# Moving the queries of batches 1 to 3 of a cross attention to another PSUM bank

### What is the reference?

```python
x = _layernorm(x + _L0_attn_ref(x, ...))             # 16 heads, two softmaxes each
x = _layernorm(x + _L0_xattn_ref(x, ctx_768, ...))   # one head, the cross attention of the change
x = _layernorm(x + _L0_ffn_ref(x, ...))              # 8 experts, one per token
x = _layernorm(x + _L1_attn_ref(x, ...))             # 16 heads, causal
x = _layernorm(x + _L1_xattn_ref(x, ctx_768, ...))   # 16 heads
x = _layernorm(x + _L1_ffn_ref(x, ...))              # 16 experts, four per token
```

```python
query = jnp.einsum('bqi,ih->bqh', image_features, Wq) + bq
key = jnp.einsum('bkt,th->bkh', text_features, Wk) + bk
value = jnp.einsum('bkt,th->bkh', text_features, Wv) + bv
scores = jnp.einsum('bqh,bkh->bqk', query, key) * scale
weights = jax.nn.softmax(scores, axis=-1)
attended = jnp.einsum('bqk,bkh->bqh', weights, value)
...
hidden = jax.nn.gelu(jnp.einsum('ecd,edf->ecf', expert_in, w1))
expert_out = jnp.einsum('ecf,efd->ecd', hidden, w2)
```

### What does the change do?

The queries of part 1 are written to bank 1 in place of bank 0, and the wait of TensorE ahead of `up0(0)` for their copy is gone. The two groups of `keep_busy` that name `B_QUERIES[1]` follow to bank 1. `scores_b(1)` keeps its own wait for the copy (`b_qc` 2).

```diff
 BANK_KEYS, BANK_VALUES = (2, 3), (0, 1)
-B_QUERIES, B_SCORES, B_WEIGHTS = (4, 0, 7), (7, 5, 5), (5, 3, 7)
+B_QUERIES, B_SCORES, B_WEIGHTS = (4, 1, 7), (7, 5, 5), (5, 3, 7)
 B_OUTPUTS = ((0, 1, 6), (1, 4, 4), (4, 6, 6), (6, B, 4))
...
             pe.wait_ge(ln_xT, nth(1, 0))
             mm(bank(BANK_OWN_LOGITS)[:, 0:E0], xTown, rw0[:], start=True, stop=True).then_inc(f_own, 1)
-            pe.wait_ge(b_qc, 2)
             up0(0)
             pe.wait_ge(a_added, 3)
             scores_b(1)
```

### What did one profiled run look like?

One profiled execution on the slowest core, in us unless ns is written; L12 is line 12 of the kernel. 1 busy time (PEld: TensorE's weight loads), 2 busy tenths in 40 slices (PEclk: granted clock), 3 DMA queues, 4 the chain that ended last, 5 costly groups with the idle time before them and its releaser, 6 DMA issues.

```text
span 197.9 us, 5077 instructions; the slowest of 8 cores (196.7 to 197.9 us)
## 1 busy us (share of the span) xinstructions
PE 177.9 (90%) x2059; PEld 122.7 (62%) x2059; DVE 116.0 (59%) x264; ACT 105.1 (53%) x178; POOL 79.1 (40%) x138
## 2 busy tenths in 40 slices
PE   2998989999999999999999879999998899999990
PEld 1343655665565555556766767999534577869980
DVE  0266887484758474858677654847383247325442
ACT  3037477767575858585636357443403219438630
POOL 7139445778686644646673421220200110015001
PEclk9999999999999999999999999999999999999996
DMA  5743320000000000035455699899600000000000
GB/s 106 176 124 70 102 58 3 0 5 0 5 3 2 3 0 3 3 104 160 136 155 144 147 188 18 154 342 358 278 3 0 0 3 0 0 2 3 0 2 15
DMA packets 9528, 14.24 MB, mean 72 GB/s; under 512 B 2864, under 2 KB 6272, under 8 KB 9248
## 3 DMA queue, kind: packets, MB, share of 16 engines
q1 hardware_dynamic: 9504, 13.91, 28.5%
HBM read 13.84 MB, written 0.07 MB: 70 GB/s over the span
## 4 chain that ended last, share of the span: by engine, by line
PE 68%; DVE 14%; ACT 10%; issue 3%; DMA 2%; POOL 1%; POOLq 0%; SPq 0%; DVEq 0%; ACTq 0%
ACT probs L1084 7%; PE ps L578 7%; PE ps L659 5%; PE ps L690 5%; PE ps L601 5%; DVE negm L1358 5%; PE ps L633 5%; PE ps L619 5%; PE ps L1046 4%; PE ps L1056 3%; PE ps L868 3%; PE ps L860 3%; PE ps L647 3%; PE ps L637 2%; PE ps L735 2%
## 5 line engine op out<-in xcount | busy, mean ns | idle before, releaser
L1084 ACT ACTIVATE probs<-ps 128x1024 f32<-128x1024 f32 (+3 forms) x40 | 36.3, 950 | 24.4 <-PE ps L637 15.0
L1358 DVE TENSOR_REDUCE negm<-ps 128x8 f32<-128x1024 f32 x32 | 37.2, 1206 | 4.6 <-PE ps L619 4.3
L578 PE MATMUL ps<-onesb 128*128 128x512 bf16 x99 | 29.2, 386 | 1.4 <-POOL mhalf L396 1.0
L1368 DVE STREAM_TRANSPOSE outT<-ps 128x512 f32<-128x512 f32 x16 | 11.5, 717 | 19.1 <-PE ps L659 19.1
L553 POOL TENSOR_SCALAR rstd<-mv 128x1 f32<-128x1 f32 x4 | 0.9, 224 | 54.2 <-DVE mv L1315 54.2
L659 PE MATMUL ps<-probs,vs 128*32 128x128 f32 x512 | 18.7, 277 | 0.0
L659 PEld LDWEIGHTS ps<-probs,vs 128*32 128x32 f32 x512 | 12.6, 109 | 6.6 <-issue 6.5
L578 PEld LDWEIGHTS ps<-onesb 128*128 128x128 bf16 x99 | 8.8, 99 | 10.3 <-issue 3.1
L619 PEld LDWEIGHTS ps<-kstack,qstack 32*128 32x128 f32 x256 | 8.9, 185 | 8.3 <-issue 8.3
L633 PEld LDWEIGHTS ps<-qstack,kstack 32*128 32x128 f32 x256 | 9.0, 185 | 6.6 <-issue 5.6
L619 PE MATMUL ps<-kstack,qstack 32*128 32x128 f32 x256 | 10.7, 281 | 2.6 <-ACT probs L1084 1.7
(11 more groups left out here) (232 smaller groups left out, 362.0 us busy)
## 6 DMA issues: line engine op xcount, KB each, us to landing
experts<-in_w1a SPq DMA_DIRECT2D x8, 256.0 KB, 3.3
experts<-in_w2a SPq DMA_DIRECT2D x8, 256.0 KB, 3.7
w1b<-in_w1b SPq DMA_DIRECT2D x1, 2048.0 KB, 20.5
w2b<-in_w2b SPq DMA_DIRECT2D x1, 2048.0 KB, 19.9
xT<-in_xT SPq DMA_DIRECT2D x2, 256.0 KB, 3.7
wproj<-in_wproj SPq DMA_DIRECT2D x16, 32.0 KB, 2.2
xres<-in_x SPq DMA_DIRECT2D x1, 512.0 KB, 4.1
wqE<-in_wqE SPq DMA_DIRECT2D x1, 512.0 KB, 12.8
```

What stands on the lines that cost most here:

```text
L578: mm(bank(at), onesb[:], fill, start=True, stop=True)
L1084: return nc.scalar.activation(o, i, f, **kw)
L1358: reduce(negm[:, n % 2, 8 * h:8 * h + 8], pair_of(use.first_bank("s", n, h)), AX.X, ALU.max, negate=True).then_inc(a_max, 1)
L1368: nc.vector.transpose(outT[:, v % 2].rearrange("p a b -> p (a b)"), bank(BANK_V)).then_inc(a_tr, 1)
```

### What were the times without the change?

| | |
|---|---|
| median of 3 runs | 199.64 us (199.17 to 199.73) |
| the profiled execution: its time, the span of its slowest core | 199.73 us, 197.9 us |
| spans of the 8 cores in it | 196.7 to 197.9 us |
| TensorE busy | 177.9 us (90%) |
| VectorE busy | 116.0 us (59%) |
| ScalarE busy | 105.1 us (53%) |
| GpSimd busy | 79.1 us (40%) |
| chain that ended last | PE 68%, DVE 14%, ACT 10%, issue 3%, DMA 2% |
| granted clock of core 2, mean | 0.992 |

### What was expected?

The prediction took the chain from query copy through first expert product and scores to the layer norm as the bound: 0.55 us idle plus 0.1 of weight load, less 0.05, gives 0.6 us, so 199.0 us, range 198.6 to 199.5.

### Faster or slower?

New time over old: 0.9971, so close to no change.

The changed kernel takes 199.34 us in the median beside 199.96 us of the kernel before, 22 executions of each. The ratio is 0.9971, with a 95% interval of 0.9958 to 0.9984: faster by 0.58 us, between 0.32 and 0.84.

The account below looks back on a forecast made before the run.

Parts of the forecast that it names:

- the two likeliest outcomes: Whole kernel: faster by over 0.3%, chance 0.50, or within 0.3%, chance 0.44; slower by over 0.3% got 0.06.
- The idle term: TensorE ahead of the first expert product: 0.55 us of waiting for ScalarE's query copy, 112.76 to 113.31 us, goes.
- The allowance: Behind the removed wait: 0.05 us taken off the 0.65 us sum for what a later wait may swallow.
- weight term: Start of the first expert product: no uncovered weight load, an estimated 0.1 us of the 0.27 between 1.16 and 0.89.
- The room behind it: Layer norm after part 1's row maxima: rstd from GpSimd at 114.60 us, so it can come 1.0 us earlier.
- the stage lies on the path: Query copy, product, scores, row maxima and layer norm form the chain of waits; the shift should reach the end.
- The way to the other side: Shifted work meets another granted clock or collides on VectorE with GpSimd's work: 200.3 us; slower by over 0.3% got 0.06.

### Why was the prediction right, and by how much its sum was short?

The prediction was 199.0 us in place of 199.64, a gain of 0.6 us, with a range of 198.6 to 199.5. Measured were 199.34 us and a gain of 0.58 us (0.32 to 0.84) in the times, and 0.71 us in the traces of the stage. The time itself lies 0.34 us above the forecast mostly because the kernel before, over 22 executions, measured 199.96 us and not the 199.64 of its first three. In per cent the gain is 0.29 (0.16 to 0.42), so the times don't settle on which side of 0.3% it lies, the line between the two likeliest outcomes that I had named.

**The main cause.** TensorE was held ahead of the first expert product until ScalarE had copied the queries of batches 1 to 3 out of the PSUM bank that the product needs, and this lay on the path to the end. With the queries in another bank and the wait gone, the product begins 0.88 us after the start of the query projection in place of 1.56, the row maxima of the scores at 2.71 us in place of 3.42, and the last layer norm of the kernel at 82.75 us in place of 83.46, on every core. With the queries moved to bank 1 but the wait left in, the last layer norm came at 83.47 us: the gain is that of the wait, and the bank alone is worth nothing.

**The size.** I counted the 0.55 us that TensorE was idle and 0.1 us for a weight load that would no longer be uncovered. The idle term is what the trace of before shows: the own logits (L881) end at 112.76 us and the product starts at 113.31. The second was too small: the product started 0.68 us earlier, not 0.55, because in the changed kernel it starts while the own logits are still running (they end at 113.01 us, the product starts at 112.88), and from its start to that of the scores it took 0.97 us in place of 1.00. Together 0.55 + 0.13 + 0.03 = 0.71 us. In the chain of waits the same 0.16 us shows as the price of the product, 1.16 us after an idle wait and 0.99 us now. I had taken 0.1 us out of the 0.27 between 1.16 and the 0.89 us that it costs behind full matmuls; it gave 0.16. With six fills of ones in front the product took just 0.89, behind the small logits it takes 0.99. That the difference is the covered weight load is my reading of these starts and prices; no run tested the load by itself.

The Trainium skill, "TensorE: Matmul & The Clock Gate", section "Step-by-step: what each phase is for", says that TensorE pulls weight loads ahead of matmuls in flight, if the row groups do not conflict or the load goes to the background weight buffer, while the matmuls keep their order. The traces agree in the pulling ahead: each weight load of this product takes 0.19 us, yet the eight matmuls of a streaming product take 0.89 us, 0.11 each, and the product's first load starts at 112.85 us, before the logits end. Which of the two conditions holds no run here shows.

**The allowance.** I took off 0.05 us for what a later wait might swallow, and named no such wait. Nothing was swallowed: 0.71 us at the row maxima of part 1, 0.71 at those of part 2, 0.71 at the end. This step of the sum failed, and with the short weight term it makes up the whole distance of 0.11 us between the forecast and the traces.

**The room behind it.** I said that the layer norm behind the maxima could come 1.0 us earlier, as its second input, the rstd that GpSimd computes, was ready by then. It came 0.71 us earlier: rstd ends at 114.86 us and the norm starts at 115.16 us, so 0.30 us of the room is left. With the scores issued ahead of the product it came 0.19 us behind rstd. The scores, which I had said would find the copy done, started 0.33 us behind its end at 113.52 us.

**That the stage lies on the path, one for one.** I said that the shift would reach the end. Six fills (matmuls of ones whose output nobody reads) put in where the hold had been made the product's start 1.29 us later and, net of the covered weight load, the scores 1.21 us later; the last layer norm came 1.21 us later.

**The way to the other side.** I named a lower clock, or a collision of VectorE with GpSimd, at 200.3 us, and put it as 1.3 us more than the gain. That sum is wrong: 200.3 lies 0.66 us above 199.64, so the 1.3 us is all that would be given back, and no row gave its size. Neither came in. GpSimd's rstd (1.04 us), the row maxima (0.53) and the layer norm (1.11) take as long as before. The granted clock of the stage is 1.00 of full speed, the upper level of 2.4 GHz, before (from 111.70 to 116.80 us) and after:

```profile
112.00:116.30 4.30, 3.58 (x27) 3.12 (x26) 2.93 (x15) 1.84 (x6) 2.27 (x3) 1.00 0.83 113
```

This is one row of the busy times by stretch of the changed kernel: bounds and length in us, busy time of TensorE's matmuls, its weight loads, VectorE, ScalarE and GpSimd, the granted clock, the share of the DMA engines, GB/s.

**What the gain was not.** It was not simply TensorE's idle time at this wait. With the old banks, and the scores issued ahead of the product, TensorE was idle for 0.64 us there and the kernel still gained 0.83 us in the trace (ratio 0.9949, 0.9919 to 0.9979), as the wait of 0.75 us ahead of the next transposes, which the changed kernel keeps, vanished.

### What carries over to other kernels?

A wait that protects a PSUM bank can be removed by taking a bank that is free at that time, and it is worth what the work behind it moves, here 0.71 us for 0.55 us of idle, as after the idle wait the product also began with no matmul running that could cover its start. Before moving buffers, look at the order of issue: with two pieces of work ready to follow a wait, try first the one that another engine waits for; here that order alone gave 0.83 us. Look also for the next wait of the same engine: here the 0.75 us ahead of the transposes stayed with the one edit and went with the other. And check the room of the input that comes second (GpSimd's rstd here).

### What did the runs show of the hardware that I had not expected?

**The eight cores run the same program with the same steps to within 0.04 us.** From the query projection to the last layer norm, 83 us, they differ by no more than that in any one of the six traces. Most of the spread of the spans is made in the first 15.5 us, where the first matmuls wait for their transfers (1.7 us between the cores of the changed kernel), and some in the end, which takes 2.6 to 3.0 us from the start of the last layer norm. The row of the first matmuls, of core 3 in the changed kernel, with the idle time before it in brackets:

```profile
5.07 9.85 PE L690 MATMUL ps<-xT,wqk 128*128 128x512 f32 x16 [3.05 <-DMA xT<-in_xT]
```

So a difference of some tenths of a microsecond is better read between two instructions of a trace than from spans: the spans of the two slowest cores differ by 0.2 us, the stage by 0.7 us.

**A core's mean granted clock can differ with no effect on the time.** In the trace of before, core 2 had a mean clock of 0.992 and core 4 one of 0.999, and both took 83.45 us from the projection to the last norm. The stretches of core 2 at its end (bounds and length in us, busy time of TensorE's matmuls, its weight loads, VectorE, ScalarE and GpSimd, the granted clock, the share of the DMA engines, GB/s), and the last of them for core 4, show why:

```profile
190.00:194.00 4.00, 2.59 (x20) 2.15 (x18) 2.69 (x8) 0.48 (x2) 0.00 (x0) 1.00 0.01 2
194.00:195.50 1.50, 0.00 (x0) 0.00 (x0) 0.48 (x2) 0.00 (x0) 0.79 (x2) 0.80 0.00 0
195.50:196.50 1.00, 0.00 (x0) 0.00 (x0) 0.05 (x1) 0.00 (x0) 0.00 (x0) 0.50 0.07 19
```

```profile
195.50:196.50 1.00, 0.00 (x0) 0.00 (x0) 0.00 (x0) 0.00 (x0) 0.00 (x0) 1.00 0.17 47
```

On both cores the last matmul ends at 192.6 us or before. On core 2 the clock is at its lower level, 1.2 GHz, from 195.5 us on, on core 4 it is still at the upper one a microsecond later. TensorE has nothing left to do by then, so it costs no time.
